# A fused four-layer fp32 network on one core: output bias by a matmul, normalised rows kept, collection weights built early, low weight halves on VectorE

### What does this kernel compute?

```python
x = x + L0_xcond(layernorm(x), ...)   # recurrent scan with attention; out = h @ W_out.T + b_out, zero once stopped
x = x + L0_ffn(layernorm(x), ...)     # 16 experts, 2 per token, 8 places per expert and sequence
x = x + L1_xcond(cond, ctx, layernorm(x), ...)   # slot attention, 3 rounds, slots drawn from q_mu, q_logsig, noise
x = x + L1_ffn(layernorm(x), ...)     # 8 gated experts, 2 per token
# L0_ffn: dispatch tokens to (expert, place), gated MLP, then
y = sum over 2 of (top_k_prob * expert_output[expert, place])
```

### What does the change do?

The bias of phase 3 is no longer multiplied by `keep` and added to `x` by GpSimd: three bf16 rows that sum to `b_out` are made at the end of phase 2, and a matmul with three rows of ones puts them into the bank ahead of the hidden states' product. ScalarE writes the normalised rows of phase 3 into their own buffer (`rows_z`), which phase 5 reads, in place of scaling them again; ScalarE also takes VectorE's half of the copies there. The collection weights of the first three of eight groups are built by VectorE in phase 6. The subtraction that gives the low halves of the last layer's weights moves from GpSimd to VectorE. The loops of phases 3, 5 and of the collection are unrolled.

```diff
+        rows_z = R1[:, :].rearrange("p (j c) -> p j c", j=NT)
...
+        AHEAD = 3
+        ahead = R7[:, 0:AHEAD * 512]
...
+        def in_order(*stages):
+            for step in range(NG + 2):
+                for fn, lag in stages:
+                    if 0 <= step - lag < NG:
+                        fn(step - lag, (step - lag) % 2)
...
-            prime(pool, "a_rstd", "x_biased")
-            def bias_x(n, u):
-                own(pool.tensor_tensor(tile4(3, u), beside(ROW["b_out"]), bc(group_of(keep, n), C), ALU.mult))
-                pool.tensor_tensor(group(X, n), group(X, n), tile4(3, u), ALU.add).then_inc(S("x_biased"), 1)
-            steps(pool, own, [(bias_x, 0), (lambda n, u: ln_rstd(pool, own, "a", 0, n, n, u, True), 1)], 10)
+            prime(pool, "a_rstd")
+            in_order((lambda n, u: ln_rstd(pool, own, "a", 0, n, n, u), 0))
...
-            own(pool.memset(V[:, :, C:C + 1], 1.0))
...
+            after(pool, "weights_turned", AHEAD - 1)
+            pool.memset(V[:, :, C:C + 1], 1.0).then_inc(S("ones"), 1)
...
-            def w_low(k, n, u):
-                if n == 0:
-                    after(pool, "outs_staged_hi", NG - 1)
-                done(pool, "w_high", k)
-                pool.tensor_tensor(wgu2[1][:, n], W1B[:, n * 512:(n + 1) * 512], ring[3][u][:], ALU.subtract)\
-                    .then_inc(S("w_low_kept"), 1)
...
-                after(dve, "x_biased", n)
...
-            def keep_hi(n, u):
-                after(dve, "dispatched", n)
-                dve.tensor_copy(BT[:, :, ds(n * 8 + 4, 4), :],
-                                bank[2 * u + 1][:].rearrange("p (b e s) -> p e b s", b=4, e=E0))\
-                    .then_inc(S("placed_hi"), 1)
-            steps(dve, own, [(places, 0), (keep_hi, 1)], 8)
+            in_order((places, 0))
...
                 tt(ring[1][u][:], ring[0][u][:], bank[2 + u][:], ALU.mult).then_inc(S("gated"), 1)
                 if p + 2 < NG:
                     ctx_stats(p + 2)
+                for j in range(2 * p, min(2 * p + 2, AHEAD * TPG)):
+                    cs, ws = slice(j % TPG * C, (j % TPG + 1) * C), slice(j * C, (j + 1) * C)
+                    own.do(tsc(ahead[:, ws], iota[:], sc1[:, j:j + 1], m1[:, j:j + 1], ALU.is_equal, ALU.mult))
+                    own.do(tsc(ring[2][0][:, cs], iota[:], sc2[:, j:j + 1], m2[:, j:j + 1], ALU.is_equal, ALU.mult))
+                    if j % TPG == TPG - 1:
+                        ws = slice(j // TPG * 512, (j // TPG + 1) * 512)
+                        own.sync()
+                        tt(ahead[:, ws], ahead[:, ws], ring[2][0][:], ALU.add)
                 dve.wait_ge(S("down"), 2 * p + 1)
                 dve.tensor_copy(OT[:, 2 * p], bank[4 + 2 * u][:].rearrange("p (b s) -> p b s", s=CAP))\
...
+                if n >= AHEAD + 2:
+                    after(dve, "weights_turned", n - 2)
...
-            steps(dve, own, [(weights, 0), (add_collected, 2)], 16)
+            for n in range(NG):
+                if n + AHEAD < NG:
+                    weights(n + AHEAD, (n + AHEAD) % 2)
+                add_collected(n, n % 2)
...
+            def w_low(k, n, u):
+                if n == 0:
+                    after(dve, "outs_staged", NG - 1)
+                    after(dve, "outs_staged_hi", NG - 1)
+                done(dve, "w_high", k)
+                tt(wgu2[1][:, n], W1B[:, n * 512:(n + 1) * 512], ring[3][u][:], ALU.subtract)\
+                    .then_inc(S("w_low_kept"), 1)
...
+            def scale_rows(n, u):
+                after(act, "a_rstd", n)
+                for q in range(TPG):
+                    j = n * TPG + q
+                    last = act.activation(rows_z[:, j], X[:, j], ACT.Identity,
+                                          bias=nm[0][u][:, q:q + 1], scale=rs[0][u][:, q:q + 1])
+                last.then_inc(S("a_z"), 1)
...
-            def scale_rows(n, u):
-                after(act, "dispatched", n - 2)
-                for q in range(TPG):
-                    j = n * TPG + q
-                    last = act.activation(ring[0][u][:, q * C:(q + 1) * C], one(X, j), ACT.Identity,
-                                          bias=nma[:, ds(j, 1)], scale=rsa[:, ds(j, 1)])
-                last.then_inc(S("rows_scaled"), 1)
-            def keep_lo(n, u):
+            prime(act, "placed")
+            def keep_placed(n, u):
                 after(act, "dispatched", n)
-                act.activation(BT[:, :, ds(n * 8, 4), :], bank[2 * u][:].rearrange("p (b e s) -> p e b s", b=4, e=E0),
-                               ACT.Copy).then_inc(S("placed_lo"), 1)
-            steps(act, own, [(scale_rows, 0), (keep_lo, 1)], 0)
+                for b in range(2):
+                    last = act.activation(BT[:, :, n * 8 + 4 * b:n * 8 + 4 * b + 4, :],
+                                          bank[2 * u + b][:].rearrange("p (b e s) -> p e b s", b=4, e=E0), ACT.Copy)
+                last.then_inc(S("placed"), 1)
+            in_order((keep_placed, 1))
...
             def hidden_out(n, u):
+                after(pe, "a_stats", n - 2)
+                mm(bank[u][:], ones3[:], bout3[0:3].unsqueeze(1).to_broadcast([3, TPG, C]), start=True, stop=False,
+                   skip_group_check=True)
                 after(pe, "hidden_staged", n)
-                after(pe, "a_stats", n - 2)
                 for q in range(TPG):
                     last = mm(bank[u][:, q * C:(q + 1) * C], ring[0][u][:, q * C:(q + 1) * C], W["WoT"],
+                              start=False, stop=True, skip_group_check=True)
+                last.then_inc(S("y"), 1)
...
+            def turn_rows(n, u):
+                after(pe, "a_z", n)
+                after(pe, "a_zT", n - 2)
+                for q in range(TPG):
+                    last = pe.transpose(bank[2 + u][:, q * C:(q + 1) * C], rows_z[:, n * TPG + q], ident[:])
+                last.then_inc(S("a_turned"), 1)
...
             def dispatch(n, u):
-                after(pe, "rows_scaled", n)
                 after(pe, "places", n)
-                after(pe, "placed_lo", n - 2)
-                after(pe, "placed_hi", n - 2)
+                after(pe, "placed", n - 2)
                 for q in range(TPG):
                     for b in range(2):
                         r = slice(b * NS, (b + 1) * NS)
-                        last = mm(bank[2 * u + b][:, q * C:(q + 1) * C], ring[0][u][r, q * C:(q + 1) * C],
+                        last = mm(bank[2 * u + b][:, q * C:(q + 1) * C], rows_z[r, n * TPG + q],
                                   ring[1][u][r, q * C:(q + 1) * C], start=True, stop=True)
                 last.then_inc(S("dispatched"), 1)
-            steps(pe, own, [(dispatch, 0)], 0)
+            in_order((dispatch, 0))
...
             def turn_collect(n, u):
-                after(pe, "weights", n)
+                if n >= AHEAD:
+                    after(pe, "weights", n - AHEAD)
                 after(pe, "weights_T", n - 2)
                 for q in range(TPG):
-                    last = pe.transpose(bank[u][:, q * C:(q + 1) * C], ring[0][u][:, q * C:(q + 1) * C], ident[:])
+                    w = ahead[:, n * 512:(n + 1) * 512] if n < AHEAD else ring[0][u][:]
+                    last = pe.transpose(bank[u][:, q * C:(q + 1) * C], w[:, q * C:(q + 1) * C], ident[:])
                 last.then_inc(S("weights_turned"), 1)
...
-            steps(pe, own, [(turn_collect, 0), (collect, 1)], 0)
+            for n in range(NG + 1):
+                if n < NG:
+                    turn_collect(n, n % 2)
+                if n:
+                    collect(n - 1, (n - 1) % 2)
             after(pe, "x_added", NG - 1)
+            pe.wait_ge(S("ones"), 1)
...
+            pool.wait_ge(s_w, 16 * 7)
+            only = [ident[:, k:k + 1].to_broadcast([P, C]) for k in range(3)]
+            own(pool.tensor_copy(bout3[:], ROW["b_out"]))
+            own(ptt(cl, ROW["b_out"], bout3[:], ALU.subtract))
+            own(ptt(pr2, bout3[:], only[0], ALU.mult))
+            own(pool.tensor_copy(bout3[:], cl))
+            own(ptt(er, cl, bout3[:], ALU.subtract))
+            own(ptt(pr, bout3[:], only[1], ALU.mult))
+            own(ptt(pr2, pr2, pr, ALU.add))
+            own(ptt(er, er, only[2], ALU.mult))
+            own(ptt(bout3[:], pr2, er, ALU.add))
```

More of the change, by code:

```diff
@@ L221, in program @@
         sm = [sb(f"sm{u}", [P, TPG]) for u in range(2)]
-        rsa = sb("rsa", [P, NT])
         kb = sb("kb", [P, NT])
-        nma = sb("nma", [P, NT])
+        bout3 = sb("bout3", [P, C], BF16)
+        ones3 = sb("ones3", [3, P], BF16)
         lg, pb, oh1, oh2, tmpE = (R7[:, i * NT * E0:(i + 1) * NT * E0].rearrange("p (j e) -> p j e", e=E0)
@@ L436, in ln_stats, with ln_rstd @@
             last.then_inc(S(mark + "_stats"), 1)
-        def ln_rstd(pool, own, mark, w, k, n, u, kept=False):
+        def ln_rstd(pool, own, mark, w, k, n, u):
             after(pool, mark + "_z", k - 2)
@@ L444, in ln_rstd @@
```

(67 more changed lines are left out.)

### What did one profiled run look like?

One profiled execution on the slowest core, in us unless ns is written; L12 is line 12 of the kernel. 1 busy time (PEld: TensorE's weight loads), 2 busy tenths in 40 slices (PEclk: granted clock), 3 DMA queues, 4 the chain that ended last, 5 costly groups with the idle time before them and its releaser, 6 DMA issues.

```text
span 1242.8 us, 32744 instructions
## 1 busy us (share of the span) xinstructions
PE 1011.7 (81%) x10207; PEld 805.6 (65%) x10207; DVE 805.6 (65%) x3133; ACT 557.9 (45%) x1662; POOL 587.3 (47%) x1140
## 2 busy tenths in 40 slices
PE   2799999999999987768681575766667999999998
PEld 1777777767777766653361454545456888888887
DVE  7754555555555554487779898989974555555555
ACT  5533333333333333546555788878764222222222
POOL 4199877777777744602229567584791000000000
PEclk9955555555555555657896787878756999999999
DMA  4000000000000001010400000000000000000000
GB/s 178 1 1 0 0 0 0 0 0 0 0 0 0 0 0 51 1 69 0 169 1 1 2 1 1 2 1 2 1 1 1 9 8 0 8 8 8 8 8 8
DMA packets 3878, 17.13 MB, mean 14 GB/s; under 512 B 1008, under 2 KB 1136, under 8 KB 3056
## 3 DMA queue, kind: packets, MB, share of 16 engines
q1 hardware_dynamic: 3824, 16.52, 3.5%
HBM read 14.42 MB, written 2.10 MB: 13 GB/s over the span
## 4 chain that ended last, share of the span: by engine, by line
PE 27%; DVE 13%; POOL 9%; issue 4%; ACT 2%; DVEq 1%; ACTq 0%; POOLq 0%
PE bank L1195 14%; PE bank L1188 9%; DVE bn L431 2%; DVE R L729 2%; POOL rs L444 2%; POOL rs L518 2%; POOL ring L527 1%; DVE mv L435 1%; DVE ring L717 1%; PE bank L1057 1%; POOL nm L442 1%; POOL ve L443 1%; DVE ring L663 1%; DVE ring L662 1%; DVE attn_top L706 1%
## 5 line engine op out<-in xcount | busy, mean ns | idle before, releaser
L976 ACT ACTIVATE ring<-bank 128x512 f32<-128x512 f32 x128 | 76.7, 599 | 217.6 <-PE bank L1195 212.4
L1195 PE MATMUL bank<-zT_high_,weights_halves 128*128 x512 | 166.1, 406 | 6.5 <-DVEq L305 3.3
L1640 PE MATMUL bank<-awb,W1B 128*128 128x4 f16 x4096 | 150.2, 167 | 0.5 <-DVE awb L1506 0.5
L1640 PEld LDWEIGHTS bank<-awb,W1B 128*128 128x128 f16 x4096 | 131.2, 105 | 24.4 <-issue 21.7
L1581 ACT ACTIVATE h<-bank,b_h 128x32 f32<-128x32 f32 x128 | 36.8, 287 | 233.0 <-PE bank L1655 233.0
L791 DVE TENSOR_TENSOR ring<-ring,bank 128x512 f32<-128x512 f32 x128 | 88.0, 688 | 70.9 <-ACT ring L976 36.8
L1188 PEld LDWEIGHTS bank<-W1B,ring 128*128 128x128 f32 x1024 | 122.9, 192 | 4.3
L1188 PE MATMUL bank<-W1B,ring 128*128 128x128 f32 x1024 | 123.3, 275 | 0.0
L1509 DVE TENSOR_REDUCE nmax<-bank 32x1 f32<-32x64 f32 x128 | 27.2, 213 | 133.9 <-PE bank L1661 133.9
L779 DVE SCALAR_TENSOR_TENSOR X<-bank,R,X 128x128 f32 x256 | 72.1, 344 | 63.3 <-PE bank L1188 63.3
L1195 PEld LDWEIGHTS bank<-zT_high_,weights_halves 128*128 128x128 f32 x512 | 93.4, 192 | 24.4 <-issue 7.5
(11 more groups left out here) (351 smaller groups left out, 2398.4 us busy)
## 6 DMA issues: line engine op xcount, KB each, us to landing
X<-x_dram SPq DMA_DIRECT2D x4, 512.0 KB, 5.8
R<-ctxT_dram SPq DMA_DIRECT2D x1, 2048.0 KB, 12.7
R<-ctx_tok_dram SPq DMA_DIRECT2D x1, 2048.0 KB, 7.7
R<-condb_dram SPq DMA_DIRECT2D x1, 2048.0 KB, 7.8
W1B<-wgu_dram SPq DMA_DIRECT2D x1, 2048.0 KB, 13.4
out_dram<-X SPq DMA_DIRECT2D x8, 256.0 KB, 2.0
W1B<-wgf_dram SPq DMA_DIRECT2D x1, 1024.0 KB, 5.2
W1B<-wdn_dram SPq DMA_DIRECT2D x1, 1024.0 KB, 15.3
```

The costliest lines, as they stand in the source:

```text
L976: act.activation(ring[f][e % 2][:], bank[f][:], ACT.Silu).then_inc(S("ffn_silu"), 1)
L1195: last = mm(ps, wgu2[w_][:, e, at:at + P], zT2[z_][:, ds(n * 512, 512)], start=(i == 0), stop=(i == 2))
L1640: last = mm(psC[g][:, 4 * p:4 * p + 4], EWp[i][:, g * (BG // 2) + p, :], awb[g][:, 2 * p:2 * p + 2, :].rearrange("p b k -> p (b k)"), star ...
```

### How long did it take before?

| | |
|---|---|
| median of 3 runs | 1243.88 us (1243.22 to 1245.37) |
| profiled execution's own time | 1244.54 us |
| its span in the profile | 1242.8 us |
| mean granted TensorE clock | 0.726 of full speed |
| busy, TensorE matmuls | 1011.7 us (81%) |
| busy, TensorE weight loads | 805.6 us (65%) |
| busy, VectorE (DVE) | 805.6 us (65%) |
| busy, GpSimd (POOL) | 587.3 us (47%) |
| busy, ScalarE (ACT) | 557.9 us (45%) |

### Faster or slower?

Change in run time: -1.1%.

The changed kernel takes 1230.47 us (median of 4 runs, 1226.72 to 1232.26) against 1243.79 us (1243.22 to 1245.37): 13.3 us less, a ratio of 0.9887 with a 95% interval of 0.9862 to 0.9912. Its profiled execution took 1230.25 us, with a span of 1228.5 us and a mean granted clock of 0.727.

The account below looks back on a forecast made before the run. The prediction counted each stage between scan and slot layer's first attention by its own limit (GpSimd, VectorE or TensorE), last experts untouched: 2 + 5 - 6 + 8 + 4 = 13 us gained, 1231 us, range 1221 to 1242.

Parts of the forecast that it names:

- Output stage: Phase 3, after the scan: GpSimd sets the pace; 18 us of bias operations removed, TensorE soon limits, so 2 us gained.
- Dispatch: Placing rows for the first experts: VectorE sets the pace and loses eight 689 ns copies; less a longer tail, 5 us gained.
- First experts: Experts' stage after the dispatch: VectorE nearly full, four masks a turn and three additions don't fit; 6 us lost.
- Collection: Stage after the first experts: three of eight weight groups, about 3 us each, leave VectorE until TensorE limits; 8 us gained.
- Noise stretch: Noise and first statistics: GpSimd loses eight 1.32 us subtractions, VectorE takes them at perhaps 0.7 us, less slowed; 4 us gained.

### Why was the prediction right in its total, and wrong in the sign of one term?

The forecast was 1231 us, 13 us less than before, and the measured time is 1230.47 us. The main cause of the gain is the move of eight subtractions from GpSimd to VectorE: with the subtraction alone put back on GpSimd the kernel took 1237.82 us, so over half of the 13.3 us hangs on it. The other terms partly cancel.

- **Output stage, forecast 2 us gained: wrong in sign, 1.2 us lost.** The prediction had GpSimd set the pace there, so that taking its two bias operations away would give something back until TensorE, with a matmul more, would limit instead. The step that failed is this gain. With the loop unrolled, the bias on GpSimd cost the stage nothing: it took 47.6 us with the bias back on GpSimd (busy 31.70 us) and 47.6 us with the bias matmul issued ahead of the transposes (GpSimd busy 13.55 us). A limit of TensorE's busy time wasn't the point either: with the matmul where the change has it, two groups took 10.58 us with TensorE busy for 7.16 us of them, and 10.56 us with TensorE busy for 10.17 us. The stage is a chain that comes round once in two groups through four engines, and the bias matmul of 0.60 us had been put into it, behind the transposes. In the five traces that leave it there the stage took 50.5 us. With the matmul ahead of the transposes the kernel took 1226.47 us, with the bias back on GpSimd and the rest unchanged 1225.28 us. So this part of the change cost 3.0 us by the stage, and 4 to 5 us by the medians, whose spreads touch that of the change. What the stage gained besides, 1.8 us (49.4 us before, 47.6 with the bias on GpSimd), hid part of it; that is the unrolled loop, the kept rows and two small GpSimd copies a group that went away, not separated.
- **Dispatch, forecast 5 us gained: 5.7 us, for another reason in part.** With VectorE's copies put back the stage took 22.9 us, against 19.8 with the change and 25.5 before: 2.0 to 3.1 us are the copies (the same dispatch took up to 20.9 us in other runs), 2.6 us the kept rows and the unrolled loop, to which the prediction gave nothing.
- **First experts, forecast 6 us lost: 3.7 us.** The mechanism was right: masks and additions were added to VectorE, its busy time rose from 20.35 to 27.45 us, and the stage grew. The term was too big because VectorE had more slack in a turn than was counted: its idle time in the stage fell by 3.4 us, from 9.35 to 5.95 us.
- **Collection, forecast 8 us gained: 6.4 us.** Without the early build, unrolled all the same, it took 34.9 us, against 36.0 before and 29.7 with the change: 1.1 us by the unrolling, 5.3 us by building ahead. Of these, 3.7 us had been paid in the stage before: the early build is a small gain, 1.6 us by the two stages that it touches and 3.9 us between the medians.
- **Noise stretch, forecast 4 us gained: 7.3 us, and 6.3 us when the slot layer behind it is counted in.** The mechanism was right, with both engines near their limits and VectorE's own operations less slowed afterwards; the size was too small, as VectorE was made to pay for about half of what left GpSimd. In the trace of the kernel before GpSimd had no wait at all from 647 to 690 us, with 41.90 us busy of the stretch's 53.03, while VectorE waited 3.0 us; GpSimd's queue was the limit, and VectorE was held up behind it. When the subtraction was left on GpSimd and an addition of the same size went to VectorE in its place, the kernel took 1230.03 us, as with the change. That speaks for the amount of work in GpSimd's queue and against the subtraction itself. The runs don't settle how much of the relief is the shorter queue and how much is VectorE's own operations no longer being slowed (the product with the noise scale fell from 1292 to 677 ns), since both come together. In the changed kernel neither engine waits from 641 to 670 us, so which of the two limits there now is not shown.

What the forecast had right is the structure: five stages, each with its own limit, to be counted one by one. That the total came out within 1 us is also luck: the errors of the output stage and of the noise stretch are about 3 us each, in opposite directions, and those of the first experts and of the collection, about 2 us each, also offset one another.

### What carries over to other kernels?

When work leaves an engine that sets the pace, look at the chain that comes round between groups before counting the gain: here an operation of 0.60 us that was added in program order behind the last step of that chain cost about 0.8 us at each turn of it, and the same operation ahead of a wait cost nothing. Where two engines in one stage are both nearly full, ask which of them never waits; in the kernel before that was GpSimd, and taking either of two jobs of 1.3 us a group off it was worth about the same (6.3 and 5.4 us up to the last experts). Undo each part of a combined change alone: of this one's parts, one costs 3 us by its stage and is hidden by the others.

### What did the runs show of the hardware?

A VectorE operation with two inputs in SBUF took 1292 ns in the stretch in which GpSimd worked without a pause, its subtraction among the work, and 677 ns when the subtraction was gone, while one with a PSUM input took 410 and 411 ns. The Trainium skill, in "SBUF — State Buffer", section "Who interferes with whom", says that VectorE's second SBUF input comes through a read interface shared with GpSimd, and that an operation with at most one SBUF input, outside the two-port modes, doesn't contend. The trace of these two operations agrees. A single SBUF input was not enough to be spared: VectorE's bit mask on `W1B` (128x512, one SBUF input) took 867 ns before and 490 ns after, and whether it ran in a two-port mode no run here shows. When GpSimd kept the subtraction and VectorE took over the addition of `b2`, the product took 810 ns, so the loss isn't fixed by the subtraction alone. GpSimd lost time too: its power operation on 128x4 elements took 1063 ns in the noise stretch before and 1441 ns after, when VectorE had the subtraction as well.

A two-input operation on 512 fp32 elements a row took GpSimd 1267 ns at its mean in the changed kernel (the addition of `b2`) and VectorE 684 ns (the same addition, moved to VectorE), a ratio of 1.85. The Trainium skill, in "GPSIMD Engine Reference", section "Elementwise — side-by-side cycle accounting", has the same addition 1.96 times as long on GpSimd at 2048 elements; the trace agrees roughly, at a quarter of that length.
